# Attention and mixture-of-experts layer on one core: three-pass first product, transposed second product, a five-load end stage

**Profile.** The page is one execution under the profiler, slowest core; times in us unless marked ns, Lnnn a source line. Parts: engine busy times, 40 slices in busy tenths (PEclk is TensorE's granted clock), DMA queues, the critical chain, the costliest instruction groups (busy, mean ns, idle before and its releaser), DMA issues.

```text
span 455.1 us, 8284 instructions
## 1 busy us (share of the span) xinstructions
PE 374.3 (82%) x2652; PEld 325.1 (71%) x2653; DVE 350.5 (77%) x1370; ACT 267.0 (59%) x814; POOL 193.1 (42%) x211
## 2 busy tenths in 40 slices
PE   2768999999999999999999999988256478999300
PEld 0656889999999998998998998977155334888300
DVE  3767898899989989999999989966676664565176
ACT  1438888888888878878878888863010002443004
POOL 3027675943642642652552553542000017775500
PEclk9969999999999999999999999999568859999855
DMA  9895000000000000000000000000199006540053
GB/s 181 281 333 96 1 1 1 1 2 1 1 2 1 1 2 1 1 1 1 1 2 1 1 1 2 1 1 2 44 296 263 1 7 51 48 28 20 5 179 92
DMA packets 34299, 22.27 MB, mean 49 GB/s; under 512 B 15529, under 2 KB 31289, under 8 KB 34129
## 3 DMA queue, kind: packets, MB, share of 16 engines
q1 hardware_dynamic: 32016, 19.89, 16.1%
q0 software_dynamic: 1280, 1.67, 4.2%
q10 hardware_dynamic: 960, 0.20, 0.3%
HBM read 17.16 MB, written 5.57 MB: 50 GB/s over the span
## 4 chain that ended last, share of the span: by engine, by line
PE 65%; DVE 20%; DMA 4%; ACT 4%; issue 3%; SPq 1%; POOL 1%; POOLq 0%; ACTq 0%; DVEq 0%
PE banks L706 15%; PE banks L708 14%; PE banks L707 14%; PE banks L747 8%; PE banks L920 5%; PE banks L908 4%; DVE kT L1081 2%; DMA xr<-in_L_attn_x_dram 2%; ACT S L576 2%; PE banks L867 2%; DVE S L1076 2%; DMA xe_sb<-h_dram,token_of 1%; DVE lane_is L1296 1%; PE banks L855 1%; ACT kT L617 1%
## 5 line engine op out<-in xcount | busy, mean ns | idle before, releaser
L484 POOL TENSOR_TENSOR S<-S,rowinv 128x512 f32<-128x512 f32 x64 | 93.8, 1467 | 127.9 <-DVE rowinv L1103 127.9
L576 ACT ACTIVATE S<-S,rowmin 128x128 f32<-128x128 f32 (+1 forms) x256 | 113.7, 448 | 34.9 <-DVE rowmin L1076 34.9
L1076 DVE CUSTOM_DVE_ANT_0 S<-banks,bias_sb 128x128 f32<-128x128 f32 (+1 forms) x256 | 76.0, 353 | 16.9 <-PE banks L708 16.7
L1081 DVE TENSOR_TENSOR pT<-banks,pT 128x512 fp32r<-128x512 f32 x96 | 65.8, 685 | 6.8 <-ACT pT L589 6.6
L747 PE MATMUL banks<-ident,S 128*128 128x128 f32 x384 | 57.7, 272 | 2.0 <-DVE pT L1081 1.6
L589 ACT ACTIVATE pT<-banks 128x512 fp32r<-128x512 f32 x96 | 56.2, 585 | 3.6 <-PE banks L747 3.6
L647 ACT ACTIVATE gT<-banks,b_sb 128x320 f32<-128x320 f32 x32 | 16.9, 527 | 68.4 <-PE banks L908 68.1
L576 ACT ACTIVATION_READ_ACCUMULATOR S<-S,rowmin 128x1 f32 x256 | 49.1, 192 | 0.0
L1081 DVE TENSOR_TENSOR kT<-banks,kT 128x512 fp32r<-128x512 f32 x64 | 43.0, 687 | 4.7 <-ACT kT L617 3.5
L747 PEld LDWEIGHTS banks<-ident,S 128*128 128x128 f32 x384 | 44.3, 140 | 3.2 <-DVE pT L1081 2.3
L1081 DVE TENSOR_TENSOR u_r<-banks,u_r 128x512 fp32r<-128x512 f32 x64 | 43.5, 680 | 3.2 <-ACT u_r L601 3.1
(11 more groups left out here) (218 smaller groups left out, 872.9 us busy)
## 6 DMA issues: line engine op xcount, KB each, us to landing
mod<-mod_dram SPq DMA_DIRECT2D x1, 2304.0 KB, 10.7
bias_sb<-band_dram SPq DMA_DIRECT2D x1, 2048.0 KB, 9.9
w_sb<-in_L_ffn_W_dram SPq DMA_DIRECT2D x1, 2048.0 KB, 13.5
y_got<-ye_dram SPq DMA_DIRECT2D x4, 512.0 KB, 5.5
ye_dram<-zeros SPq DMA_DIRECT2D x1, 1024.0 KB, 13.7
h_dram<-hn SPq DMA_DIRECT2D x1, 1024.0 KB, 7.5
ye_dram<-hn SPq DMA_DIRECT2D x1, 1024.0 KB, 9.1
out_dram<-out_sb SPq DMA_DIRECT2D x4, 256.0 KB, 2.3
```

Of the source, the lines that this page charges most:

```text
L484: t_(part, part, rowinv[:, r, HG * k:HG * k + HG].unsqueeze(2) .to_broadcast([P, HG, hi - lo]), op=ALU.mult).then_inc(normed, 1)
L576: nc.scalar.activation(part, part, ACT.Exp, scale=-1.0, bias=rowmin[:, r, k:k + 1], accum_out=rowsum[:, r, k:k + 1]).then_inc(expd, 1)
L1076: v.tensor_tensor_reduce(out=dst, in0=src, in1=row, scale=-1.0, scalar=3e38, op0=ALU.add, op1=ALU.min, accum_out=rowmin[:, r, col:col + 1] ...
L1081: return v.tensor_tensor(dst, src, high.bitcast(f32), op=ALU.subtract)
```

**Old kernel.**

| | us |
|---|---|
| median of 3 runs | 457.6 (457.16 to 459.59) |
| the profiled execution | 456.85 |
| its span | 455.1 |
| TensorE busy in the span | 374.3 (82%) |
| VectorE busy | 350.5 (77%) |
| ScalarE busy | 267.0 (59%) |
| GpSimd busy | 193.1 (42%) |
| mean granted TensorE clock | 0.927 of full speed |

**Task.**

```python
xe = x[tok]                                   # E = 8 experts, cap = 320 tokens each
h1 = einsum('ech,ehf->ecf', xe, W1) + b1      # 128 -> 512
h1 = gelu(h1)
y  = einsum('ecf,efh->ech', h1, W2) + b2      # 512 -> 128
out = zeros_like(x).at[tok].add(y * gate)     # each token in up to two experts
out = out + hidden
ffn = layer_norm(out, gamma, beta)
result = x + gb * ffn
```

**Modification.**

- **First product.** W1 goes to `w1_raw`, which shares its memory with `y_got`. After the search's exponential ScalarE makes W1's high part, eight copies of 512 columns; after `rank_is` VectorE makes its low part, eight subtractions of 512 columns. `xeT` gets both parts too: ScalarE copies from PSUM (`x_part`), then VectorE subtracts (`rows_in`). `first` becomes 4 `mm3` of 320 columns.
- **Second product.** W2 is the stationary operand and gelu's output the moving one: 4 float32 products of 320 columns into bank 6 give y transposed. ScalarE moves it to `yT` with b2 as a bias per partition (`y_part`), and `expert_out` transposes two or three tiles back, into bank 7, for the last expert into bank 0. TensorE's order becomes `first(e)`, `expert_out(e-2)`, `expert_in(e+1)`, `second(e-1)`, and after the loop `second(7)`, `expert_out(6)`, `expert_out(7)`. ScalarE's is `y_part(e-2)`, four gelus, `x_part(e+1)`.
- **`y_base`** is the `hidden` row alone; b2 is loaded as 8 numbers a partition. The middle tile of a pair is written whole, with the odd expert.
- **Tables.** A one-column Gelu stands ahead of the experts, and a one-column Sqrt behind them.
- **End stage.** Five loads of 2, 4, 4, 4 and 2 tiles, the second and fourth of them issued by ScalarE. Merging follows a chunk behind; the reciprocal root is ScalarE's Sqrt, VectorE's reciprocal and one correction step. VectorE finishes six tiles by itself, in two instructions each (`centre`, and times `rstd` plus `xr`); ScalarE normalises ten. Results stay in `hn`.

```diff
-    CHUNKS = ((0, 4), (4, 8), (8, 12), (12, 16))
-    ON_ACT = 3
-    OUT_ORDER = (0, 3, 1, 2)
+    CHUNKS = ((8, 10), (0, 4), (4, 8), (12, 16), (10, 12))
+    NORM_ACT, NORM_DVE = (1, 2, 0), (3, 4)
+    ACT_TILES = slice(0, 10)
...
-        w1_sb = sb("w1_sb", [P, E, F])
+        w1_r = sb("w1_r", [P, 2, E, F], f32r)
         w2_sb = sb("w2_sb", [P, E, FT, C])
         y_got = sb("y_got", [P, NT, 2, C])
+        w1_raw = y_got[:, :, :, :].rearrange("p t k n -> p (t k n)").rearrange("p (e f) -> p e f", e=E)
...
-        xeT = sb("xeT", [P, E // 2, 2 * CAP])
+        xeT = sb("xeT", [P, 2, E // 2, 2 * CAP], f32r)
+        yT = sb("yT", [P, 2, 2 * CAP])
-        out_sb = sb("out_sb", [P, NT, C])
-        b2_bc = sb("b2_bc", [P, E, C])
+        b2_sb = sb("b2_sb", [P, E])
-        y_base = sb("y_base", [P, 2, 3, C])
+        y_base = sb("y_base", [P, 2, PAIR, C])
...
-            nc.vector.tensor_tensor(out_sb[:, lo:hi, :], hn[:, lo:hi, :], xr[:, lo:hi, :], op=ALU.add
+            nc.vector.tensor_tensor(hn[:, lo:hi, :], hn[:, lo:hi, :], xr[:, lo:hi, :], op=ALU.add
...
+        def tiles_in(e):
+            return range(PAIR // 2 + 1) if e % 2 == 0 else range(PAIR // 2 + 1, PAIR)
+        def tiles_out(e):
+            return range(PAIR // 2) if e % 2 == 0 else range(PAIR // 2, PAIR)
+        def rows_of(e):
+            return PAIR * (e // 2) + (PAIR // 2) * (e % 2)
+        def rows_bank(e):
+            return 7 if e < E - 1 else 0
+        def slots_of(e):
+            return slice(CAP * (e % 2), CAP * (e % 2 + 1))
...
-            sp.dma_start(w1_sb[:, :, :], W1.rearrange("e c f -> c e f")).then_inc(ld_w1, 16)
+            sp.dma_start(w1_raw, W1.rearrange("e c f -> c e f")).then_inc(ld_w1, 16)
...
-            sp.dma_start(b2_bc[:, :, :], b2.partition_broadcast(P)).then_inc(ld_b2, 16)
+            sp.dma_start(b2_sb[:, :], b2.rearrange("e p -> p e"), allow_slow_non_contiguous=True).then_inc(ld_b2, 16)
...
             sp.wait_ge(y_sent, 16 * PAIR * E // 2)
-            for s, (lo, hi) in enumerate(CHUNKS):
-                sp.dma_start(y_got[:, lo:hi, :, :], by_token[:, lo:hi, :, :]).then_inc(ld_y[s], 16)
+            for s in (0, 2, 4):
+                load_rows(sp, s)
             out_tiles = out.rearrange("b (t p) n -> p (b t) n", p=P)
-            for count, s in enumerate(OUT_ORDER):
+            for count, s in enumerate(NORM_DVE + NORM_ACT):
...
                 sp.wait_ge(out_made, count + 1)
-                sp.dma_start(out_tiles[:, lo:hi, :], out_sb[:, lo:hi, :]).then_inc(st_out, 16)
+                sp.dma_start(out_tiles[:, lo:hi, :], hn[:, lo:hi, :]).then_inc(st_out, 16)
...
-                    pool.wait_ge(y_copied, 6 * q + (1, 2, 4, 5, 6)[t])
+                    pool.wait_ge(y_copied, PAIR * q + t + 1)
...
+            act.wait_ge(ld_w1, 16)
             for e in range(E):
+                nc.scalar.activation(w1_r[:, HI, e, :], w1_raw[:, e, :], ACT.Copy).then_inc(w1_high, 1)
+            def x_part(e):
+                act.wait_ge(x_ready, e + 1)
+                here = tiles_in(e)
+                nc.scalar.activation(xeT[:, HI, e // 2, here[0] * P:(here[-1] + 1) * P],
+                                     banks[:, e % 2, 0:len(here) * P], ACT.Copy).then_inc(x_high, 1)
+            def y_part(e):
+                act.wait_ge(y_ready, e + 1)
+                if e >= 4 and e % 2 == 0:
+                    act.wait_ge(rows_ready, e - 2)
+                nc.scalar.activation(yT[:, e // 2 % 2, slots_of(e)], banks[:, 6, 0:CAP], ACT.Identity,
+                                     bias=b2_sb[:, e:e + 1]).then_inc(yT_copied, 1)
+            act.wait_ge(ld_b2, 16)
+            nc.scalar.activation(root_of_one[:, :], ident[:, 0:1], ACT.Gelu)
+            x_part(0)
+            for e in range(E + 2):
+                if e >= 2:
+                    y_part(e - 2)
+                if e >= E:
+                    continue
                 for f in range(FT):
                     act.wait_ge(f_ready, FT * e + f + 1)
                     if e >= 2:
                         act.wait_ge(y_ready, e - 1)
                     nc.scalar.activation(gT[:, e % 2, f, :], banks[:, 2 + f, 0:CAP], ACT.Gelu,
                                          bias=b1_sb[:, e, f:f + 1]).then_inc(gelu_done, 1)
-            for s, (lo, hi) in enumerate(CHUNKS[:ON_ACT]):
-                act.wait_ge(fin_stats, 1)
-                for t in range(lo, hi):
+                if e + 1 < E:
+                    x_part(e + 1)
+            nc.scalar.activation(root_of_one[:, :], ident[:, 0:1], ACT.Sqrt)
+            act.wait_ge(y_sent, 16 * PAIR * E // 2)
+            for s in (1, 3):
+                load_rows(act, s)
+            act.wait_ge(fin_var, 1)
+            nc.scalar.activation(nwt[:, 2, :], nwt[:, 0, :], ACT.Sqrt).then_inc(fin_root, 1)
+            act.wait_ge(fin_stats, 1)
+            for s in NORM_ACT:
+                for t in range(*CHUNKS[s]):
                     nc.scalar.activation(hn[:, t, :], hn[:, t, :], ACT.Identity, scale=rstd[:, t:t + 1],
...
-                pe.wait_ge(ld_w1, 16)
+                pe.wait_ge(w1_low, e + 1)
                 for f in range(FT):
                     if e >= 1:
                         pe.wait_ge(gelu_done, FT * (e - 1) + f + 1)
-                    mm(banks[:, 2 + f, 0:CAP], w1_sb[:, e, f * P:(f + 1) * P],
-                       xeT[:, e // 2, CAP * (e % 2):CAP * (e % 2 + 1)],
-                       start=True, stop=True).then_inc(f_ready, 1)
+                    mm3(banks[:, 2 + f, 0:CAP], lambda a: w1_r[:, a, e, f * P:(f + 1) * P],
+                        lambda a: xeT[:, a, e // 2, slots_of(e)], True, True).then_inc(f_ready, 1)
...
             def second(e):
-                pe.wait_ge(gelu_done, FT * (e + 1))
                 pe.wait_ge(ld_w2, 16)
+                if e >= 1:
+                    pe.wait_ge(yT_copied, e)
+                for f in range(FT):
+                    pe.wait_ge(gelu_done, FT * e + f + 1)
+                    last = mm(banks[:, 6, 0:CAP], w2_sb[:, e, f, :], gT[:, e % 2, f, :],
+                              start=f == 0, stop=f == FT - 1)
+                last.then_inc(y_ready, 1)
+            def expert_out(e):
+                pe.wait_ge(yT_copied, e + 1)
+                if 1 <= e < E - 1:
+                    pe.wait_ge(y_copied, rows_of(e))
+                for k, t in enumerate(tiles_out(e)):
+                    last = tr(banks[:, rows_bank(e), k * C:(k + 1) * C], yT[:, e // 2 % 2, t * P:(t + 1) * P], ident[:, :])
+                last.then_inc(rows_ready, 1)
+            expert_in(0)
+            for e in range(E):
+                first(e)
                 if e >= 2:
-                    pe.wait_ge(y_copied, 3 * (e - 2) + 3)
-                for k, (tile, first_row, end_row) in enumerate(y_tiles(e)):
-                    lo = tile * P + first_row - CAP * (e % 2)
-                    for f in range(FT):
-                        last = mm(banks[first_row:end_row, 6 + e % 2, k * C:(k + 1) * C],
-                                  gT[:, e % 2, f, lo:lo + end_row - first_row], w2_sb[:, e, f, :],
-                                  start=f == 0, stop=f == FT - 1)
-                last.then_inc(y_ready, 1)
-            expert_in(0)
-            for e in range(E + 1):
-                if e < E:
-                    first(e)
+                    expert_out(e - 2)
                 if e + 1 < E:
                     expert_in(e + 1)
                 if e >= 1:
                     second(e - 1)
+            second(E - 1)
+            expert_out(E - 2)
+            expert_out(E - 1)
...
+            for e in range(E):
+                dve.wait_ge(w1_high, e + 1)
+                v.tensor_tensor(w1_r[:, LO, e, :], w1_raw[:, e, :], w1_r[:, HI, e, :].bitcast(f32),
+                                op=ALU.subtract).then_inc(w1_low, 1)
             def rows_in(e):
-                lo, hi = tiles_of(e)
-                dve.wait_ge(x_ready, e + 1)
-                v.tensor_copy(xeT[:, e // 2, lo * P:hi * P], banks[:, e % 2, 0:(hi - lo) * P]).then_inc(x_copied, 1)
+                dve.wait_ge(x_high, e + 1)
+                here = tiles_in(e)
+                part = slice(here[0] * P, (here[-1] + 1) * P)
+                v.tensor_tensor(xeT[:, LO, e // 2, part], banks[:, e % 2, 0:len(here) * P],
+                                xeT[:, HI, e // 2, part].bitcast(f32), op=ALU.subtract).then_inc(x_copied, 1)
...
+                if e >= 4 and e % 2 == 0:
+                    dve.wait_ge(y_copied, PAIR * (q - 1))
+                for t in here:
+                    last = v.tensor_scalar(y_base[:, q % 2, t, :], xe_sb[:, q, t, 0:C],
+                                           rank_is[:, PAIR * q + t, 0:1], None, op0=ALU.mult)
+                last.then_inc(base_made, 1)
...
-                                           ).then_inc(y_copied, 1)
+                dve.wait_ge(rows_ready, e + 1)
+                for k, t in enumerate(tiles_out(e)):
```

(96 more changed lines are left out.)

44 lines of the change are left out of this document (9 added, 35 removed).

**Predicted.** TensorE was taken to pace the experts, whose stage ends with expert 6's row and five serial scatters. Gains of 1.65 there and 1.9 in the end stage, 3.55 together, took the median from 457.6 to 454.1, range 452.4 to 457.8.

**After the run.** Change in run time: -1.0%.

Measured: 452.89 us, median of 4 runs (452.23 to 453.71), against 457.38 before; ratio 0.9895, 95% interval 0.9857 to 0.9934. A second series gave 452.91 against 457.87, ratio 0.9901, interval 0.9877 to 0.9925. Forecast was 454.1 within 452.4 to 457.8: the sign and the range held, the gain was 4.5 to 5.0 where 3.5 was forecast. The profiled execution took 452.73 us, its span 450.0 (before 456.85 and 455.1).

A forecast was written before the change was run, and what follows sets the result against it.

The forecast's parts named there:

- The bound: Experts' stage: TensorE sets the pace; the end is a chain, expert 6's row written, then five scatters in series.
- upper bound of the gain: Last scatters: at most 3.1 us gained, where GpSimd's own queue is reached (423.69 - 420.6).
- First product: Each expert's first product: twelve float32r passes of 320 columns at 0.146, with type change 1.83 us against 2.26.
- Rival 3: First product: 320-column passes as slow as float32, 0.283 each, period 6.2, median 466.5; chance 0.05.
- Periods: TensorE per expert: 4.53 us with two tiles transposed each way, 4.75 with three, against 5.43.
- forecast middle: Experts' stage: from expert 1's first product at 385.45 to the sixteenth scatter at 422.05.
- From `first(7)` to the sixteenth scatter: Experts' end: first(7) at 413.0, a 0.7 us stall before second(7), its end at 420.4, sixteenth scatter at 422.05.
- The start: Experts' start: the change adds time; expert 1's first product starts at 385.45 instead of 384.74.
- Rival 1: Experts' start: longer TensorE holes drop its clock to half; gain 2.0, median 455.6; chance 0.13.
- the 1.65: Last scatters: the sixteenth goes at 422.05, 1.65 us earlier than 423.69; bounds 0.5 and 3.1.
- Rival 2: First gathers: W1's low-part subtractions on VectorE delay them 4.5 us; loss 1.0, median 458.6; chance 0.07.
- End stage: After the scatters: shared first loads, statistics done at 442.3, last addition 450.85 against 452.37; with the store 1.9 us gained.

The follow-up runs named there:

- x5: Changed kernel with expert 7's second product in bank 1, without waiting, and expert 6's transposes back between its halves: 450.82 us, ratio 0.9837.
- x7: Changed kernel with the edits of x3, x4 and x5 together: 450.82 us, ratio 0.9855.
- x3: Changed kernel with added idle matmuls keeping TensorE busy where the experts start: 452.0 us, ratio 0.9877.
- x4: Changed kernel with the subtractions for W1's low part spread over the experts instead of eight in a row: 451.05 us, ratio 0.9872.
- x9: Changed kernel with the second product, y_base, b2 load and scatters' waits as before; three-pass first product and new end stage kept: 453.34 us, ratio 0.9902.
- x2: Kernel of before with only the new end stage: 454.06 us, ratio 0.9925.
- x8: Changed kernel with the first product as before (float32, W1 and x unsplit); transposed second product and new end stage kept: 454.59 us, ratio 0.9909.
- x1: Changed kernel with the end stage of before, so the experts' part of the change alone: 454.74 us, ratio 0.9947.
- x6: Changed kernel with all five loads of y_got issued by SyncE alone: 453.28 us, ratio 0.9893.

**Why the prediction was right, and where it was off.**

- **The bound** was read rightly: the experts' time ends where expert 6's rows meet the five last scatters. `x5` shows it by moving just that. The upper bound of the gain was not: it put the point where GpSimd's own queue is reached at 420.6, but 399.09 + 15 x 1.29 is 418.4, and in `x7` the sixteenth scatter comes 46.5 after the first gather, 419.3 on the old kernel's time.
- **First product.** A pass at 320 columns is 0.147 at full clock, forecast 0.146. Rival 3 is refuted. So close a hit has luck in it: the two rows of the forecast give 0.138 and 0.143 in proportion, and it shows no working for 0.146.
- **Periods.** Forecast 4.53 and 4.75, measured 4.35 and 4.57. The term too large was the second product: I priced it at the old first product's 2.26, start to start, and that held 0.1 of a gap at the change of kind; it takes 2.15. The first product took 1.76, not 1.83; no change of type is seen on top of its twelve passes. From expert 1's first product to expert 7's there are 26.3 us where 27.5 was forecast; this 1.2 explains the 1.1 by which the forecast middle of 36.6 is too long.
- **From `first(7)` to the sixteenth scatter** 9.18, forecast 9.05, before 6.28; the stall 0.66, forecast 0.7. The cost of delivering later was sized rightly in sum, with 5.3 to the stall's end where 5.1 was forecast.
- **The start** was forecast at 12.65 (385.45 less 372.80). It is 12.4 to 12.6 with the clock up in `x3`, `x4` and `x7`, whose starts are edited, 13.06 in `x9`, and 13.9 to 14.2 with the clock down. Rival 1 came true in the profile and near its price, yet was wrong as a cost of the change: the old kernel has the same fall (`x2`, and 13.71 in `x8`). Its premise, that the clock stays up in the old kernel, rested on one execution.
  What the change itself costs at the start is 0.4 to 0.6 with the clock down (against `x2`) and, in the one unedited start with the clock up, 1.1 (`x9`, 13.06 against 11.94).
- **Two misses that cancel.** From the first gather to the sixteenth scatter the forecast has 49.25, the profile 49.43, before 50.89. That looks like a hit for the 1.65, but the start was 1.29 longer and the middle 1.11 shorter than forecast. The profile's sixteenth scatter at 421.00 is early, too, because its first gather was 1.23 earlier, which is not the change.
- **Ports.** Rival 2's size is refuted: the fourth gather goes out 0.86 later, not 4.5. That the subtractions slow the gathers is shown by `x4`, how they do is not. The Trainium skill (SBUF — State Buffer, SBUF: two separate sides) has the port pair that VectorE and GpSimd share held for one whole instruction, while the other engine is blocked. A single subtraction takes 0.6 here (eight in 4.91), and the 0.28 and 0.49 by which two gathers grew lie below that, so they don't contradict it; rival 2 had taken all eight for one block. Whether a gather is an operation that this rule is about, no run shows.
- **End stage.** Forecast 19.87 from issue to last addition (450.85 less 430.98), measured 19.30 and 19.23. The step at fault is the landing of the loads: I let the first share with the second queue's and land after 3.94, and VectorE reach its third chunk at 6.87 without a wait; the first landed after 3.15, and the third chunk started at 6.56, when its load had landed. The chunks from there took 0.17 less than forecast, the rest 8.47 where 8.55 was forecast (the reciprocal 0.25). For the old end stage the terms listed add up to 10.3 and not to the 11.3 given: VectorE's normalising of four tiles (1.1) is missing from the list; the 11.3 itself is right. The last store ends 2.39 after the last addition, before 2.73.
  The rule of the Trainium skill by which rings take turns (DMA: Bandwidth & Descriptors, Queues, rings and completion order) would have given 3.9, an estimate that takes the turns as equal shares. With two queues the first load landed after 2.8 to 3.2, with one after 2.75, so no run shows such an even sharing at the first load.
- **The sum.** Profiles with the clock down in both: 3.46 in the middle, 0.4 to 0.6 lost at the start, 2.1 in the end stage, 0.34 in the store: 5.3 to 5.5. The median span went from 456.1 (40 runs of the kernel before) to 450.55 (4 runs) and 450.8 (6 runs), 5.3 to 5.6. About 0.5 of that is missing from the times: it is time outside the span, told below, and its cause is open.

**What to carry to other kernels.**

Where a stage ends in a serial queue, follow the piece that starts the last run of that queue: 6.4 us saved on TensorE between expert 1 and expert 7 (26.3 for 32.7) arrived as 3.5, and a new order of the last calls gave 1.5 more. Split a result into distances inside one execution before comparing profiles; whether the clock fell in the profiled execution was worth 0.9 to 1.8 us, as much as a part of the edit. A small first load let the consumer start 0.8 sooner, but a later load's landing set the end: look for the wait that ends last before crediting the first. A second queue was worth nothing.

**What I had not expected of the hardware.**

- The granted clock at the experts' start was about 0.5 for 3 to 3.5 us in seven of the ten profiles in which nothing was added to keep TensorE busy there, and full in the other three (before, `x4`, `x9`), without a pattern by kernel that I could find. TensorE's idle time around expert 0's transposes doesn't tell them apart either: 0.77 and 1.17 us in the changed kernel, where the clock fell, 1.55 and 1.17 in `x9`, where it didn't. A fall cost 0.9 to 1.8 us of the start (13.94 to 14.20 against 12.36 to 13.06, in the old kernel 13.57 against 11.94). With idle matmuls in the gap (`x3`, `x7`) it stayed up in both; at three in ten that would happen by chance once in eleven, so it is likely, not shown, that they hold it.
- A float32r pass of 320 columns costs 0.147 at full clock and 0.267 at half: less than twice.
- Time outside the span: all 40 runs of the kernel before have 1.70 to 1.80 us of it. The changed kernel has 1.72 to 2.73 in its ten runs, with a mean of 2.2, and `x1`, `x3`, `x4`, `x5`, `x6` and `x7` have extra time there too; `x2`, `x8` and `x9`, each with one of the products as before, stay at 1.70 to 1.86. What it is lies outside the trace and is left open.
